# Dealing out anew the order of the interaction layers and the work of the first unit in a recommendation tower

## The edit

The tail of each layer-3 stage of units 0 and 1 (all items from the seventh on) goes behind layer 2 of the next unit, as that of unit 2 already did. In layer 1 of units 1 to 3 GpSimd makes tile 3 and VectorE three tiles instead of four. In layer 2 of unit 0 GpSimd makes four tiles instead of five, and VectorE takes its twelve as single tiles. Unit 0's square moves from ScalarE to GpSimd and into the middle of layer 1; its first x is evicted half by ScalarE and half by VectorE; ScalarE copies 14 picked tiles, VectorE two (7 and 8, after its first two layer-2 products); the picks are interleaved otherwise; and eight warming matmuls ahead of layer 2 become three. The loads of unit 3 wait piece by piece for the products of unit 0 that free their place.

```diff
--- before.py
+++ after.py
@@ -21,7 +21,7 @@
 RING = 12
 POOL_SLOTS = 3
 KEPT = 4
-WARM = (7, 12, 8)
+WARM = (7, 12, 3)
 BURSTS = (6, 11, 13)
 ACCS = 3
 H1, H2 = 512, 256
@@ -48,32 +48,49 @@
     return k if kind == 0 else SMALL[0] + k
 
 
+ITEM_ORDER = {(2, False): "DDPDDPDDPDDPDDDD", (2, True): "DDPDPDPDPDPD", (3, False): "DDPDPDPDPDPD", (3, True): "DDPDPDPDPDPD"}
+
+
 def pool_tiles(layer, u):
 
-    return () if layer == 1 else (4, 5, 6, 7, 8)
+    if (layer, u) == (2, 0):
+        return (4, 5, 6, 7)
+    if layer == 1:
+        return (3,) if u else ()
+    return 4, 5, 6, 7, 8
 
 
 def steps_of(layer, u):
 
     if layer == 1:
-        return ((0, 1), (1, 1), (2, 1), (3, 1)) if u == 0 else ((0, 2), (2, 2))
+        return ((0, 1), (1, 1), (2, 1), (3, 1)) if u == 0 else ((0, 2), (2, 1))
+    if (layer, u) == (2, 0):
+        return ((0, 1), (1, 1), (2, 1), (3, 1), (8, 1), (9, 1), (10, 1), (11, 1), (12, 1), (13, 1), (14, 1), (15, 1))
     return ((0, 1), (1, 1), (2, 2), (9, 2), (11, 2), (13, 2), (15, 1))
 
 
 def items(layer, u):
 
     steps = [("step", i) for i in range(len(steps_of(layer, u)))]
+    pool = [("pool", i) for i in range(len(pool_tiles(layer, u)))]
+    if layer == 1 and u:
+        return [(steps if kind == "D" else pool).pop(0) for kind in "DPD"] + [("square", 0)]
     if layer == 1:
-        return steps + [("square", 0)]
-    pool = [("pool", i) for i in range(len(pool_tiles(layer, u)))]
-    return (steps[0:2] + pool[0:1] + steps[2:3] + pool[1:2] + steps[3:4] + pool[2:3] + steps[4:5] + pool[3:4]
-            + steps[5:6] + pool[4:5] + steps[6:])
+        return steps[:2] + [("square", 0)] + steps[2:]
+    return [(steps if kind == "D" else pool).pop(0) for kind in ITEM_ORDER[layer, u > 0]]
+
+
+
+
+def piece_of(layer, u, start=0, end=None):
+
+    return layer, u, items(layer, u)[start:end]
 
 
 CUT = 6
-PIECES = [(1, 0, items(1, 0)), (2, 0, items(2, 0)), (1, 1, items(1, 1)), (3, 0, items(3, 0)), (2, 1, items(2, 1)),
-          (1, 2, items(1, 2)), (3, 1, items(3, 1)), (2, 2, items(2, 2)), (1, 3, items(1, 3)),
-          (3, 2, items(3, 2)[:CUT]), (2, 3, items(2, 3)), (3, 2, items(3, 2)[CUT:]), (3, 3, items(3, 3))]
+PIECES = [piece_of(1, 0), piece_of(2, 0), piece_of(1, 1), piece_of(3, 0, 0, CUT), piece_of(2, 1), piece_of(3, 0, CUT),
+          piece_of(1, 2), piece_of(3, 1, 0, CUT), piece_of(2, 2), piece_of(3, 1, CUT),
+          piece_of(1, 3), piece_of(3, 2, 0, CUT), piece_of(2, 3), piece_of(3, 2, CUT), piece_of(3, 3)]
 
 ENDS = [n for n, (layer, u, todo) in enumerate(PIECES) if todo[-1] == items(layer, u)[-1]]
 STAGES = [PIECES[n][:2] for n in ENDS]
@@ -114,7 +131,7 @@
 
 X_FIRST = (1, 0), (2, 0), (2, 1), (2, 2), (1, 3), (2, 3)
 
-DVE_COPIES = (6, 7, 8)
+DVE_COPIES = (7, 8)
 ACT_COPIES = tuple(t for t in range(T) if t not in DVE_COPIES)
 
 
...
@@ -294,10 +313,14 @@
                 load(2, t, count)
             load_first(3)
 
-            sp.wait_ge(prod_ready, made(3, 0))
-            sp.wait_ge(pool_ready, pool_made(3, 0))
-            sp.wait_ge(square_ready, 1)
+            sp.wait_ge(first_square_ready, 1)
             for t, count in LOADS:
+                for i, (at, n) in enumerate(steps_of(3, 0)):
+                    if at < t + count and t < at + n:
+                        sp.wait_ge(prod_ready, made(3, 0, i))
+                for i, at in enumerate(pool_tiles(3, 0)):
+                    if t <= at < t + count:
+                        sp.wait_ge(pool_ready, POOL_PLACES[3, 0, i] + 1)
                 load(3, t, count)
             for half in range(2):
                 own = slice(K * half, K * half + K)
@@ -313,13 +336,14 @@
         def _(pool):
             def product(layer, u, i):
                 t, k = pool_tiles(layer, u)[i], POOL_PLACES[layer, u, i]
+                other = first[u] if layer == 1 else x_pool[layer - 1, u]
                 if i == 0:
-                    pool.wait_ge(x_pool_ready, X_AT[layer - 1, u] + 1)
+                    pool.wait_ge(*((first_in[u], 16) if layer == 1 else (x_pool_ready, X_AT[layer - 1, u] + 1)))
                 pool.wait_ge(*loaded(u, t))
                 if k >= POOL_SLOTS:
                     pool.wait_ge(pool_free, k - POOL_SLOTS + 1)
                 nc.gpsimd.tensor_tensor(prod_pool[:, k % POOL_SLOTS, :], tiles(u, t, 1)[:, 0, :],
-                                        x_pool[layer - 1, u][:, :], ALU.mult).then_inc(pool_ready, 1)
+                                        other[:, :], ALU.mult).then_inc(pool_ready, 1)
 
             pool.wait_ge(ids_in, 16)
             for k in range(M - FIRST_BIG):
@@ -330,6 +354,9 @@
                     rows[:, m * D:(m + 1) * D], None, tables[k],
                     bass.IndirectOffsetOnAxis(ap=ids_sb[:, m:m + 1], axis=0)).then_inc(
                         gathered[[k < end for end in BURSTS].index(True)], 16)
+            pool.wait_ge(*loaded(0, 0))
+            nc.gpsimd.tensor_tensor(square[:, 0, :], tiles(0, 0, 1)[0:M, 0, :], tiles(0, 0, 1)[0:M, 0, :],
+                                    ALU.mult).then_inc(first_square_ready, 1)
             for layer, u, todo in PIECES:
                 for kind, i in todo:
                     if kind == "pool":
...
@@ -441,13 +469,19 @@
             sums = 0
             for n, (layer, u, todo) in enumerate(PIECES):
                 if (layer, u) == (2, 0):
-                    for t in DVE_COPIES:
-                        dve.wait_ge(tile_picked, t + 1)
-                        nc.vector.tensor_copy(tiles(0, t, 1)[:, 0, :], tile_bank[t % G]).then_inc(tiles_by_dve, 1)
-                    dve.wait_ge(tiles_by_dve, len(DVE_COPIES))
+                    lower = acc[ACC[1, 0]][K:P, 0:H]
+                    dve.wait_ge(prod_free, used(1, 0))
+                    nc.vector.tensor_scalar(x[1, 0][K:P, H:N], lower, 0.0, None, ALU.max).then_inc(x_by_dve, 1)
+                    dve.wait_ge(x_by_act, 1)
+                    nc.vector.tensor_scalar(x[1, 0][0:K, H:N], lower, 0.0, None, ALU.max).then_inc(x_by_dve, 1)
+                    dve.wait_ge(x_by_dve, 2)
                 steps = [i for kind, i in todo if kind == "step"]
                 for i in steps:
                     multiply(layer, u, i)
+                    if (layer, u) == (2, 0) and i < 2:
+                        t = DVE_COPIES[i]
+                        dve.wait_ge(tile_picked, t + 1)
+                        nc.vector.tensor_copy(tiles(0, t, 1)[:, 0, :], tile_bank[t % G]).then_inc(tiles_by_dve, 1)
                     if layer > 1 and i == steps[-2]:
 
                         while ENDS[sums] <= n - (2 if n + 1 < len(PIECES) else 1):
@@ -476,32 +510,54 @@
                     act.wait_ge(square_free, u - 1)
                 nc.scalar.activation(square[:, u % 2, :], tiles(u, 0, 1)[0:M, 0, :], ACT.Square).then_inc(square_ready, 1)
 
-            def after(s):
-
-                layer, u = STAGES[s]
-                src = acc[ACC[layer, u]][:, 0:H]
-                if layer == 1:
+            def finish_of(layer, u):
+
+                if layer == 1 and u:
                     act.wait_ge(square_free, u + 1)
                 else:
                     act.wait_ge(prod_free, used(layer, u))
 
-                def on_both_halves(to):
-                    for blk in range(2):
-                        for half in range(2):
-                            last = nc.scalar.activation(to[K * half:K * half + K, blk * H:(blk + 1) * H],
-                                                        src[K * blk:K * blk + K, :], ACT.Relu)
-                    return last
-
-                if (layer, u) in X_FIRST:
-                    on_both_halves(x[layer, u]).then_inc(x_ready, 1)
-                    on_both_halves(x_pool[layer, u]).then_inc(x_pool_ready, 1)
-                elif layer < 3:
-                    on_both_halves(x_pool[layer, u]).then_inc(x_pool_ready, 1)
-                    act.wait_ge(x_pool_ready, X_AT[layer, u] + 1)
-                    nc.scalar.activation(x[layer, u], x_pool[layer, u][:, :], ACT.Copy).then_inc(x_ready, 1)
+            def evict_x(layer, u):
+
+                finish_of(layer, u)
+                src = acc[ACC[layer, u]][:, 0:H]
+                for blk in range(2):
+                    for half in range(2):
+                        last = nc.scalar.activation(x[layer, u][K * half:K * half + K, blk * H:(blk + 1) * H],
+                                                    src[K * blk:K * blk + K, :], ACT.Relu)
+                last.then_inc(x_ready, 1)
+
+            def evict_x_pool(layer, u):
+
+                finish_of(layer, u)
+                src = acc[ACC[layer, u]][:, 0:H]
+                for blk in range(2):
+                    for half in range(2):
+                        last = nc.scalar.activation(x_pool[layer, u][K * half:K * half + K, blk * H:(blk + 1) * H],
+                                                    src[K * blk:K * blk + K, :], ACT.Relu)
+                last.then_inc(x_pool_ready, 1)
+
+            def keep(s):
+
```

(75 more changed lines are left out.)

## The computation

```
e = stack([tbl_f[ids[:, f]] for f in range(32)], axis=1)        # (1024, 32, 16), fp32
xk, outs = e, []
for W in (W0, W1, W2):                                          # (32, 32, 64), (32, 64, 64), (32, 64, 64)
    xk = relu(einsum('bmd,bhd,mhk->bkd', e, xk, W))             # (1024, 64, 16)
    outs.append(sum(xk, axis=2))
h = concatenate([concatenate(outs, axis=1), dense_ctx], axis=1) # (1024, 208)
h = relu(h @ W_top1 + b_top1)                                   # 512
h = relu(h @ W_top2 + b_top2)                                   # 256
y = h @ W_top3                                                  # (1024, 1)
```

## Where the time went without the edit

| what | before |
|---|---|
| median of 3 runs | 114.69 us (114.52 to 115.32) |
| the profiled execution's own time | 115.38 us |
| its span, slowest core (core 2) | 113.6 us; cores 111.9 to 113.6 us |
| TensorE matmul busy | 96.6 us, 85% |
| VectorE busy | 85.6 us, 75% |
| GpSimd busy | 62.4 us, 55% |
| ScalarE busy | 40.1 us, 35% |

### Its profile

The page is one execution under the profiler, slowest core; times in us unless marked ns, Lnnn a source line. Parts: engine busy times, 40 slices in busy tenths (PEclk is TensorE's granted clock), DMA queues, the critical chain, the costliest instruction groups (busy, mean ns, idle before and its releaser), DMA issues.

```text
span 113.6 us, 1935 instructions; the slowest of 8 cores (111.9 to 113.6 us)
## 1 busy us (share of the span) xinstructions
PE 96.6 (85%) x745; PEld 57.9 (51%) x745; DVE 85.6 (75%) x115; ACT 40.1 (35%) x97; POOL 62.4 (55%) x57
## 2 busy tenths in 40 slices
PE   5949800496999999789999969999969999999993
PEld 2549700131343466256666346666435666558690
DVE  0787896055848992899999699999599999991220
ACT  0310000015759844990101990300994009300132
POOL 0776077600004970399990199992086998893000
PEclk9985996569999999999999999999999999999999
DMA  2896693008499999999999999999700000000000
GB/s 29 142 289 144 133 268 130 6 3 208 110 192 307 309 335 311 263 327 316 329 349 254 317 306 340 299 199 171 155 27 0 0 6 0 0 0 0 6 0 0
DMA packets 7035, 18.68 MB, mean 164 GB/s; under 512 B 2177, under 2 KB 3170, under 8 KB 5874
## 3 DMA queue, kind: packets, MB, share of 16 engines
q1 hardware_dynamic: 5058, 18.14, 57.1%
q10 hardware_dynamic: 1552, 0.31, 1.9%
q0 software_dynamic: 416, 0.11, 1.3%
HBM read 17.97 MB, written 0.59 MB: 163 GB/s over the span
## 4 chain that ended last, share of the span: by engine, by line
PE 35%; issue 28%; POOL 24%; DVE 5%; ACT 4%; DMA 2%; DVEq 0%; POOLq 0%
PE acc L580 20%; POOL prod_pool L321 19%; POOL spread L329 5%; PE acc L574 4%; PE bank L628 3%; DMA spread<-table,ids_sb 2%; DVE spread L344 2%; PE bank L616 2%; PE acc L680 2%; PE bank L574 2%; ACT x_pool L491 1%; ACT bank L491 1%; PE bank L673 1%; PE bank L670 1%; PE bank L622 1%
## 5 line engine op out<-in xcount | busy, mean ns | idle before, releaser
L321 POOL TENSOR_TENSOR prod_pool<-spread,x_pool 128x512 f32<-128x512 f32 x40 | 49.8, 1285 | 31.0 <-ACT x_pool L491 30.1
L381 DVE TENSOR_TENSOR prod<-spread,bank 128x1024 f32<-128x1024 f32 (+1 forms) x66 | 61.0, 992 | 7.0 <-ACT bank L491 5.3
L580 PE MATMUL acc<-prod,w 128*64 128x256 f32 x416 | 54.0, 382 | 0.6 <-DVE prod L381 0.4
L580 PEld LDWEIGHTS acc<-prod,w 128*64 128x64 f32 x416 | 28.7, 137 | 18.0 <-issue 3.5
L580 PE MATMUL acc<-prod_pool,w 128*64 128x256 f32 x160 | 24.5, 384 | 3.0 <-POOL prod_pool L321 2.9
L329 POOL DMA_INDIRECT spread<-table,ids_sb x13 | 12.4, 956 | 9.6 <-PE bank L574 3.5
L491 ACT ACTIVATE bank<-acc 64x256 f32<-64x256 f32 x24 | 8.6, 357 | 25.2 <-PE acc L580 25.0
L580 PEld LDWEIGHTS acc<-prod_pool,w 128*64 128x64 f32 x160 | 10.5, 136 | 10.6 <-POOL prod_pool L321 6.5
L628 PE MATMUL bank<-zeros 128*128 128x512 bf16 x19 | 7.6, 579 | 8.8 <-DMA spread<-table,ids_sb 7.6
L491 ACT ACTIVATE x_pool<-acc 64x256 f32<-64x256 f32 x32 | 12.1, 378 | 0.4
L504 ACT ACTIVATE relu_out<-acc 128x256 f32<-128x256 f32 x12 | 4.6, 385 | 17.4 <-PE acc L580 17.1
(11 more groups left out here) (48 smaller groups left out, 48.7 us busy)
## 6 DMA issues: line engine op xcount, KB each, us to landing
spread<-x_scratch SPq DMA_DIRECT2D x9, 1024.0 KB, 18.7
spread<-x_scratch SPq DMA_DIRECT2D x6, 512.0 KB, 12.9
w<-w SPq DMA_DIRECT2D x2, 512.0 KB
first<-x_scratch SPq DMA_DIRECT2D x3, 256.0 KB, 17.3
w_top<-wt SPq DMA_DIRECT2D x2, 384.0 KB, 21.7
x_scratch<-xt SPq DMA_DIRECT2D x3, 192.0 KB, 2.6
spread<-small SPq DMA_DIRECT2D x2, 256.0 KB
w_top<-wt SPq DMA_DIRECT2D x1, 512.0 KB, 23.5
```

The lines of the kernel that those rows point to most:

```text
L321: nc.gpsimd.tensor_tensor(prod_pool[:, k % POOL_SLOTS, :], tiles(u, t, 1)[:, 0, :], x_pool[layer - 1, u][:, :], ALU.mult).then_inc(pool_re ...
L381: nc.vector.tensor_tensor(prod[:, at * N:(at + count) * N].rearrange("p (t n) -> p t n", n=N), tiles(u, t, count), other.rearrange("p (a n ...
L580: last = nc.tensor.matmul(to[K * blk:K * blk + K, :], w, moving[:, blk * H:(blk + 1) * H], start=start, stop=stop)
```

## On the chip

New time over old: 0.9719, so faster.

| what | before | after |
|---|---|---|
| median | 114.62 us (114.52 to 115.32, 4 runs) | 111.66 us (111.08 to 112.12, 4 runs) |
| ratio | | 0.9719, 95% interval 0.9674 to 0.9763 |
| profiled span, slowest core | 113.6 us (core 2) | 109.3 us (core 0) |
| VectorE's transpose begins | 23.98 us | 23.05 us |
| from there to layer 2's first eviction | 20.26 us | 19.30 us |

An execution more than 1.5% above the fastest of its kernel is taken as slow and left out of the ratios; of all the runs here that is one, of 112.72 us.

A forecast was written before the change was run, and what follows sets the result against it. TensorE was taken to bound the kernel from unit 0's layer 2 on. From 114.7 us, 2.0 us for the tails and 1.7 us for unit 0 came off, giving 111.0 us, range 109.3 to 112.8.

The forecast's parts named there:

- The tails' term: TensorE at layer-3 stages: moved tails fill the second and third holes of 1.1 to 1.2 us; 2.3 us saved, 2.0 net.
- the first hole: TensorE's idle stretch at the first layer-3 stage: has no tail to fill it and stays, perhaps 0.3 us longer.
- Unit 0's term: Unit 0 up to layer 2's first eviction: TensorE reaches it at 42.5 instead of 44.24 us, 1.7 us saved.
- The steps up to GpSimd: Unit 0: layer 1 ends near 31.6 us, x is there near 32.4, GpSimd begins near 34.0 instead of 35.64.
- The step that failed: Unit 0's layer 2: TensorE, held by GpSimd's first product, should reach the first eviction 1.7 us sooner.
- GpSimd's layer-1 tile: Layer 1 of later units: the tile relieves VectorE, which isn't the limit, so 0 saved.
- The feared half clock: Unit 0's layer 2: fewer warming matmuls halve the clock, 16 tiles cost 7.1 us more, 118.1 us; slower overall: 0.06.

## Looking back

### Why the prediction was right, and which of its terms was off

The forecast was 111.0 us, 2.0 us from the tails and 1.7 from unit 0; measured were 111.66 us and a ratio of 0.9719. By the traces the tails gave 2.37 us and unit 0 0.96: one term was too small and the other too large, and that their errors partly offset each other is luck.

**The main cause: two idle stretches of TensorE filled.** TensorE bounds the layers, and in the kernel before it stood idle 0.95 us at the start of each of three layer-3 stages, waiting for GpSimd's first product, which waits for ScalarE's evictions of layer 2's x. With the tail of the layer-3 stage before put behind that layer 2, TensorE has work while ScalarE evicts. With the tails alone moved in the kernel before, three such waits became one, the period of a unit fell from 17.66 to 16.42 us, and the time from 114.63 to 112.46 us (ratio 0.9826). That is about two thirds of the gain. The Trainium skill, page Perfetto Trace Analysis, section Identifying Performance Opportunities, says that matmul busy share is no good measure of how near TensorE is to its roofline, and that one should find the gaps on the limiting engine and what blocks them. The trace bears out the second half: the three gaps and what they waited for showed where the time was, where the busy share moved only from 85% to 87%. How near TensorE is to its roofline no run here shows.

**The tails' term was a little small: 2.0 us forecast, 2.37 in the trace.** One such idle stretch, a hole, was taken at 1.1 to 1.2 us, from 17.66 us less 37 tiles of 0.446. Filling one gave 17.66 - 16.42 = 1.24 us with the tails alone and 1.28 in the changed kernel: 0.95 of waiting, and the rest in tiles that start alone (0.58 us to the next record instead of 0.43). Two make 2.5 us; near the end TensorE then waits 0.19 us for GpSimd's first product of unit 3's layer 2, which it did not before, and 0.1 us less for that of its layer 3. The 0.3 us by which the first hole should grow did not come: it is 0.96 us before and 0.95 after.

**Unit 0's term was mis-sized: 1.7 us forecast, 0.96 measured.** With unit 0's redealing alone made in the kernel before, the first layer-2 eviction came 19.30 us after the transpose instead of 20.26, and the time was 113.63 us against 114.63. The steps up to GpSimd nearly held: it was to begin 1.64 us sooner and began 1.45 us sooner (33.26 against 35.64 us, the transposes 0.93 us apart). Layer 1 ended 0.9 us sooner, as forecast; from there to GpSimd's start it took 2.6 us, where 2.4 was forecast and 3.15 was measured before. The step that failed is that this reaches the first eviction whole: from GpSimd's first product on TensorE to that eviction it took 7.27 us before and 7.76 after. Behind that product TensorE works without a pause, and there the change puts three picks (the small matmuls that spread unit 0's embeddings) where two stood. A pick between two tiles costs 0.33 us itself, and the tile ahead of it or behind it 0.15 more, since tiles follow each other at 0.43 us and a lone one takes 0.58: 0.48 us, and 1.45 - 0.48 is 0.97. With one pick of the changed kernel moved ahead of that product, the 7.76 us were 7.27 again and the first eviction came 18.97 us after the transpose. How much of the earlier start the square, the two-engine eviction and the pick fewer each brought was not measured one by one. (The prediction also counted seven picks ahead of the end of layer 1; there were eight, and after the change seven. The one fewer was right.)

The Trainium skill, page TensorE: Matmul & The Clock Gate, section Part 2: What happens when you issue a matmul, says that an isolated matmul can't hide its drain while a stream does. The trace has a difference of that kind, 0.58 us for a tile of four records between picks and 0.43 in a stream; but a pick follows such a tile at once, so whether the drain is what costs the 0.15 us no run here shows.

**GpSimd's layer-1 tile: forecast 0, measured 0.** With the tile back on VectorE the kernel took 111.57 us, and from the transpose to the last layer-3 tile 79.42 us instead of 79.36. The step held, narrowly: VectorE was then busy for all 16.42 us of the period, with the tile on GpSimd for 15.97 of 16.38. With two holes filled, VectorE has next to no idle time left beside TensorE.

**The feared half clock did not come.** With five warming matmuls fewer the granted clock stayed at 1.00, the level of 2.4 GHz, in unit 0 from 26 us on, with picks and layer-1 tiles on TensorE up to the three warming matmuls that were left. With eight put back in the changed kernel it was 1.00 from 26.2 us on, and GpSimd's first product was used 0.56 us later: the warming had become part of the line that TensorE works through, since the x behind it comes sooner. With three, TensorE reached the first layer-2 tile 0.19 us before its product was there; with eight it had no wait.

### What to carry to other kernels

When the limiting engine idles at the start of each dependent stage, split the stage before and put its tail there; price a hole by the period less the work, not by the idle time alone (0.95 us idle cost 1.28). When a wait is shortened, count what the engine has to do in a line behind it: a small foreign matmul between tiles costs its time and the break in the stream (0.48 us), and less where the engine would have waited (moved ahead of GpSimd's product it put that off by 0.16 us). An engine with idle time before a change may have next to none after it, so measure again which engine limits before the next change.

### What was not expected of the hardware

The moment at which the granted clock comes back to 2.4 GHz in the lookup phase differs between executions of nearly the same program. In the changed kernel TensorE ran the lookup phase's warming matmuls from 20.44 us on, and the clock, granted at 0.50, was at 1.00 from 23.5 us. In the run with eight warming matmuls ahead of layer 2, which is the same program up to there, they ran from 20.19 us on and the clock was at 0.50 until about 26.2 us: the first pick took 0.63 us at 25.28 us, against 0.39 us at 25.67 us in the changed kernel and in the five other traces. Counted from the transpose, the first layer-1 tile began 0.48 us later in that run, which no change to the layers explains. The loss lies behind the transpose, so counting from the transpose does not take it out; the two runs can be compared from the start of the warming matmuls ahead of layer 2 (31.51 and 31.49 us).
